# A four-layer graph kernel: the r and z gates accumulated in one PSUM bank, attention scores in two row tiles

**Trace summary.** How to read it: one execution, slowest core, us unless ns; L and a number is a source line. 1 busy time by engine, 2 the same in 40 slices (tenths; PEclk the granted TensorE clock), 3 DMA queues, 4 the chain that set the end, 5 groups by cost and what they waited for, 6 DMA issues and landing times.

```text
span 1494.6 us, 27313 instructions
## 1 busy us (share of the span) xinstructions
PE 1411.4 (94%) x8768; PEld 1194.3 (80%) x8768; DVE 1227.9 (82%) x3824; ACT 1037.6 (69%) x2716; POOL 567.2 (38%) x843
## 2 busy tenths in 40 slices
PE   4677999999999999999999999999999999999985
PEld 4556888888888888888888888888888888878864
DVE  5556898988889898888989888898988888897865
ACT  3464858677685867768596776859677685967643
POOL 2334253433425243342624434262444426242300
PEclk7889999999999999999999999999999999999998
DMA  5010101020110102011010201101020110101000
GB/s 151 15 29 15 29 12 47 1 58 1 30 29 15 43 1 57 1 29 29 15 43 1 58 1 29 29 15 43 1 57 2 29 30 15 30 1 43 1 15 14
DMA packets 41294, 39.90 MB, mean 27 GB/s; under 512 B 3776, under 2 KB 41152, under 8 KB 41152
## 3 DMA queue, kind: packets, MB, share of 16 engines
q1 hardware_dynamic: 41152, 38.16, 10.1%
HBM read 12.98 MB, written 8.39 MB: 14 GB/s over the span
## 4 chain that ended last, share of the span: by engine, by line
PE 86%; DVE 6%; ACT 4%; issue 2%; DMA 1%; POOL 1%; SPq 0%; ACTq 0%; DVEq 0%; POOLq 0%
PE GP L257 8%; PE GP L258 8%; PE GP L259 8%; PE MP L257 6%; PE MP L259 6%; PE MP L258 6%; PE GQ L257 6%; PE GQ L258 6%; PE GQ L259 6%; PE GP L956 5%; PE MP L1055 3%; PE MP L1063 2%; PE CP L257 2%; PE GQ L1127 2%; PE CP L1006 2%
## 5 line engine op out<-in xcount | busy, mean ns | idle before, releaser
L437 POOL TENSOR_TENSOR p<-p,prd 128x512 f32<-128x512 f32 x128 | 133.3, 1042 | 363.1 <-DVE prd L810 363.1
L542 ACT ACTIVATE p<-p,pnm 128x128 f32<-128x128 f32 x512 | 198.7, 396 | 9.7 <-DVE pnm L804 9.7
L257 PE MATMUL GP<-a_lo,w_hi 128*128 128x512 f32 x384 | 157.4, 410 | 0.0
L258 PE MATMUL GP<-a_hi,w_lo 128*128 128x512 f32 x384 | 151.7, 395 | 0.0
L259 PE MATMUL GP<-a_hi,w_hi 128*128 128x512 f32 x384 | 151.6, 395 | 0.0
L609 ACT ACTIVATE hv<-GP,bias_v 128x512 f32<-128x512 f32 x96 | 65.3, 680 | 86.5 <-PE GP L259 86.4
L800 DVE CUSTOM_DVE_ANT_0 p<-MP,mask 128x128 f32<-128x128 f32 x512 | 118.1, 286 | 2.1 <-issue 2.0
L386 POOL TENSOR_TENSOR cln_ve<-cln_mv,eps 128x2 f32<-128x2 f32 x64 | 26.8, 419 | 200.2 <-DVE cln_mv L711 200.2
L542 ACT ACTIVATION_READ_ACCUMULATOR p<-p,pnm 128x1 f32 x512 | 100.0, 195 | 0.0
L257 PE MATMUL CP<-w_lo,c_hi 128*128 128x256 f32 (+1 forms) x256 | 81.2, 317 | 17.6 <-DVE c_lo L730 16.2
L885 DVE TENSOR_TENSOR hv<-hv,ht 128x512 f32<-128x512 f32 x96 | 66.2, 689 | 31.1 <-ACT hv L609 31.1
(11 more groups left out here) (198 smaller groups left out, 4864.5 us busy)
## 6 DMA issues: line engine op xcount, KB each, us to landing
kd_both<-k_both SPq DMA_DIRECT2D x128, 128.0 KB, 2.6
xin<-in_x SPq DMA_DIRECT2D x16, 512.0 KB, 4.2
out<-hv SPq DMA_DIRECT2D x16, 512.0 KB, 2.9
p<-in_w SPq DMA_DIRECT2D x2, 256.0 KB, 4.6
p<-in_wqkv SPq DMA_DIRECT2D x2, 256.0 KB, 6.0
pt<-in_w SPq DMA_DIRECT2D x2, 256.0 KB, 3.3
hu<-in_w SPq DMA_DIRECT2D x2, 256.0 KB, 4.4
rt<-in_w SPq DMA_DIRECT2D x2, 256.0 KB, 5.0
```

The lines of the kernel that those rows point to most:

```text
L257: pe.matmul(dst, lhs[0], rhs[1], start=start, stop=False)
L258: pe.matmul(dst, lhs[1], rhs[0], start=False, stop=False)
L437: pool.tensor_tensor(p, p, prd[b % 2][:, block_heads(k_)].unsqueeze(2).to_broadcast((128, HB, N)), ALU.mult).then_inc(sc_norm, 1)
L542: last = act.activation(p[:, h_, :], p[:, h_, :], ACT.Exp, bias=pnm[b % 2][:, h_:h_ + 1], scale=SCALE, accum_out=pden[b % 2][:, h_:h_ + 1])
```

**Timings so far.**

| what | before |
|---|---|
| median of three runs | 1496.27 us |
| the profiled execution's own time | 1496.48 us |
| its span in the trace | 1494.6 us |
| TensorE (PE) busy | 1411.4 us, 94% |
| VectorE (DVE) busy | 1227.9 us, 82% |
| ScalarE (ACT) busy | 1037.6 us, 69% |
| GpSimd (POOL) busy | 567.2 us, 38% |
| PE's share of the chain that ended last | 86% |
| mean granted TensorE clock | 0.979 of full speed |

**Reference program.**

```python
# layer 2: 8 heads of 32 features
attn = jnp.einsum('bhnd,bhmd->bhnm', q, k) * scale
attn = jnp.where(attn_mask[None, None] == 0, -jnp.inf, attn)
attn = jax.nn.softmax(attn, axis=-1)
o = jnp.einsum('bhnm,bhmd->bhnd', attn, v)
...
# layer 3: three steps, a_in == a_out here, as both matrices are adj
z = jax.nn.sigmoid(_lin(av, w3_w, w3_b) + _lin(h, u3_w, u3_b))
r = jax.nn.sigmoid(_lin(av, w4_w, w4_b) + _lin(h, u3_w, u3_b))
hv = jnp.tanh(_lin(av, w5_w, w5_b) + _lin(r * h, u5_w, u5_b))
h = (1.0 - z) * h + z * hv
```

**Modification.** For the gates, h times U3 (`g_hu`) is left in its bank of GQ; W4 times a is added to it there for r; ScalarE reads r's tanh straight from the bank; then (W3 - W4) times a is added in the same bank, which gives z, and ScalarE reads z's tanh from it. The copy of h times U3 (`g_hucopy`) and the two sums on VectorE (`g_rsum`, `g_zsum`) are gone. z's matmuls wait for r's tanh; `g_v` no longer waits for r's sum. The result of a group has its own tile `res` and no longer lies in `hv`.

For the scores, each matmul over 128 rows and 512 columns becomes two over 64 rows and 256 columns, in the upper and the lower half of the array's rows, each with its own bank of MP. A graph's scores are one part instead of two. K is spread once per group by four DMAs instead of twice. All the order lists are new.

```diff
+            def spread_k(g):
+                if later(g):
+                    sp.wait_ge(sc_mm, scores(g, 0))
+                else:
+                    sp.wait_ge(k_zeros, 1)
+                sp.wait_ge(k_lo, KB * g + KB)
...
-                    sp.dma_start(dst[r, :, h, :, :], src[r, :, own, :]).then_inc(k_spread, 16)
+                    sp.dma_start(dst[r, :, h % 2, :, :], src[r, :, :, :]).then_inc(k_spread, 16)
...
-                act.wait_ge(r_sum, step(g, n) + 1)
-                act.activation(rt[:, k_, :, :], rt[:, k_, :, :], ACT.Tanh, bias=bias_r[:, k_:k_ + 1], scale=0.5).then_inc(r_tanh, 1)
+                act.wait_ge(r_mm, step(g, n) + 1)
+                act.activation(rt[:, k_, :, :], feat(GQ)[:, k_, :, :], ACT.Tanh, bias=bias_r[:, k_:k_ + 1], scale=0.5).then_inc(r_tanh, 1)
...
-            def score(g, n):
-                b, k_ = divmod(n, KB)
+            def score(g, b):
...
-                three(pe, MP[:, k_, :], (fhi[:, k_, b, :], flo[:, k_, b, :]),
-                      (kd_hi[:, k_, :, b % 2, :], kd_lo[:, k_, :, b % 2, :]), True, True).then_inc(sc_mm, 1)
+                halves = [slice(64 * t, 64 * t + 64) for t in range(2)]
+                for k_ in range(KB):
+                    cols = slice(k_ * 2 * N, k_ * 2 * N + 2 * N)
+                    for q_, kd, first, end in ((fhi, kd_lo, True, False), (flo, kd_hi, False, False),
+                                               (fhi, kd_hi, False, True)):
+                        for t, rows in enumerate(halves):
+                            last = pe.matmul(MP[:, t, cols], q_[rows, k_, b, :], kd[rows, k_, :, b, :], start=first, stop=end)
+                            if k_ == KB - 1 and end:
+                                last.then_inc(sc_mm, 1)
...
-                features(GQ, o, U3, hhi, hlo).then_inc(hu_mm, 1)
+                features(GQ, o, U3, hhi, hlo, stop=False).then_inc(hu_mm, 1)
...
-                features(GP, o, W4, ahi, alo).then_inc(r_mm, 1)
+                features(GQ, o, W4, ahi, alo, start=False).then_inc(r_mm, 1)
...
-                pe.wait_ge(hu_copied, step(g, n) + 1)
                 pe.wait_ge(a_lo, step(g, n - o) + KB)
-                features(GQ, o, W3, ahi, alo).then_inc(z_mm, 1)
+                pe.wait_ge(r_tanh, step(g, n) + 1)
+                features(GQ, o, W34, ahi, alo, start=False, again=True).then_inc(z_mm, 1)
...
-                pe.wait_ge(r_sum, step(g, n) + 1)
+                pe.wait_ge(a_lo, step(g, n - n % KB) + KB)
                 features(GP, n % KB, W5, ahi, alo, stop=False)
```

More of the change, by code:

```diff
@@ L40 @@
 TENSOR_ORDER = """
[L41 to L45, removed]
@@ L46 @@
-    g_turn.2+0 m_mix.3+1 g_a.4+0 g_turn.3+0 m_proj.0+1 g_a.5+0 m_proj.1+1 c_y.0+3 c_y.1+3 g_hu.4+0 g_r.4+0
-    g_hu.5+0 g_r.5+0 g_z.4+0 g_z.5+0 g_v.4+0 g_v.5+0 g_u5.4+0 g_u5.5+0 c_out0.0+3 m_x3t+1 g_a.0+1 g_a.1+1
-    g_turn.4+0 m_x2t.0+2 m_x2t.1+2 c_out0.1+3 g_turn.5+0 m_k.0+2 m_k.1+2 g_hu.0+1 m_v.0+2 m_v.1+2 m_q.0+2
+    g_turn.2+0 m_proj.0+1 m_proj.1+1 g_turn.3+0 g_a.4+0 c_y.1+3 g_a.5+0 g_hu.4+0 g_hu.5+0 g_r.4+0 g_r.5+0
+    g_z.4+0 g_z.5+0 c_out0.0+3 g_v.4+0 g_u5.4+0 g_v.5+0 g_u5.5+0 m_x3t+1 c_out0.1+3 g_a.0+1 m_x2t.0+2
@@ new lines @@
+    m_x2t.1+2 g_turn.4+0 g_a.1+1 g_turn.5+0 m_k.0+2 m_k.1+2 g_hu.0+1 m_v.0+2 m_v.1+2 m_q.0+2 m_q.1+2 g_r.0+1
+    g_hu.1+1 m_score.0+2 g_r.1+1 g_v.0+1 g_z.0+1 m_score.1+2 g_v.1+1 c_x1t.0+3 m_turn.0+2 c_x1t.1+3 g_u5.0+1
+    g_u5.1+1 m_turn.1+2 c_h.0+3 g_z.1+1 c_h.1+3 g_turn.0+1 m_mix.0+2 c_h.2+3 c_h.3+3 m_score.2+2 g_turn.1+1
+    g_a.2+1 m_turn.2+2 c_s2+3 g_hu.2+1 m_turn.3+2 g_a.3+1 m_mix.1+2 g_hu.3+1 m_score.3+2 g_r.2+1 c_et+3
+    g_r.3+1 c_hp.0+3 m_turn.4+2 c_hp.1+3 g_v.2+1 m_turn.5+2 g_v.3+1 m_mix.2+2 g_z.2+1 g_u5.2+1 m_turn.6+2
@@ L49 @@
+    m_turn.7+2 c_y.0+4 g_u5.3+1 m_mix.3+2 g_z.3+1
 """
 SCALAR_ORDER = """
[L51 to L59, removed]
@@ L60 @@
-    g_hucopy.4+1 c_yhi.1+4 c_norm1.0+3 g_rtanh.4+1 g_hucopy.5+1 m_norm0.1+2 g_rtanh.5+1 g_rhi.4+1 g_rhi.5+1
-    g_vtanh.4+1 g_ztanh.4+1 c_norm1.1+3 g_ztanh.5+1
+    m_khi.1+2 g_ahi.1+1 m_vcopy.0+2 m_vcopy.1+2 m_qhi.0+2 m_qhi.1+2 c_norm0.0+3 g_rtanh.0+1 g_norm+0
+    m_exp.0+2 g_rtanh.1+1 g_rhi.0+1 g_rhi.1+1 c_norm0.1+3 m_exp.1+2 c_x1hi.0+3 g_ztanh.0+1 c_x1hi.1+3
+    m_ptcopy.0+2 g_vtanh.0+1 m_exp.2+2 g_vtanh.1+1 m_ptcopy.1+2 g_ztanh.1+1 c_hcopy.0+3 g_hhi.0+1
+    c_hcopy.1+3 m_ohi.0+2 g_hncopy.0+1 g_hhi.1+1 c_hcopy.2+3 m_exp.3+2 c_hcopy.3+3 g_hncopy.1+1 m_exp.4+2
@@ new lines @@
+    m_ptcopy.2+2 m_ptcopy.3+2 g_ahi.2+1 g_ahi.3+1 m_ohi.1+2 c_exp+3 m_exp.5+2 g_rtanh.2+1 c_etcopy+3
+    m_exp.6+2 g_rtanh.3+1 g_rhi.2+1 m_ptcopy.4+2 g_rhi.3+1 c_eluexp.0+3 m_ptcopy.5+2 m_exp.7+2 m_ohi.2+2
+    c_eluexp.1+3 g_ztanh.2+1 g_vtanh.2+1 m_ptcopy.6+2 m_ptcopy.7+2 g_vtanh.3+1 m_ohi.3+2 g_ztanh.3+1
+    g_hncopy.2+1 g_hhi.2+1 c_yhi.0+4 g_hhi.3+1 g_hncopy.3+1 g_ahi.4+1 g_ahi.5+1 m_norm0.0+2 c_yhi.1+4
+    g_rtanh.4+1 g_rtanh.5+1 g_rhi.4+1 m_norm0.1+2 c_norm1.0+3 g_rhi.5+1 g_ztanh.4+1 g_vtanh.4+1 c_norm1.1+3
@@ L62 @@
+    g_ztanh.5+1 g_vtanh.5+1 m_ht+2 m_h0hi+2 m_x2hi.0+3 m_x2hi.1+3 g_ahi.0+2 m_khi.0+3
 """
 VECTOR_ORDER = """
[L64 to L72, removed]
@@ L73 @@
-    m_klo.0+3 m_klo.1+3 g_stats+1 g_alo.0+2 c_x1sum.0+4 c_stats.0+4 g_alo.1+2 c_x1sum.1+4 m_qlo.0+3
-    m_qlo.1+3 g_rsum.0+2
+    c_stats.0+3 c_x1sum.1+3 m_qlo.0+2 m_qlo.1+2 m_max.0+2 c_stats.1+3 g_rh.0+1 m_max.1+2 g_rh.1+1 g_rlo.0+1
+    m_prd.0+2 m_max.2+2 g_rlo.1+1 m_max.3+2 m_prd.1+2 c_x1lo.0+3 c_x1lo.1+3 g_update.0+1 g_update.1+1
+    m_olo.0+2 g_hlo.0+1 m_prd.2+2 g_hlo.1+1 m_max.4+2 m_prd.3+2 m_max.5+2 c_scores+3 g_alo.2+1 m_prd.4+2
+    m_olo.1+2 g_alo.3+1 c_erd+3 m_max.6+2 g_rh.2+1 m_prd.5+2 m_max.7+2 c_eluin.0+3 g_rh.3+1 m_prd.6+2
@@ new lines @@
+    g_rlo.2+1 c_eluin.1+3 g_rlo.3+1 c_eluout.0+3 m_prd.7+2 m_olo.2+2 c_stats.2+3 c_eluout.1+3 g_update.2+1
+    m_olo.3+2 g_update.3+1 m_obias.0+2 g_hlo.2+1 m_stats.0+2 g_hlo.3+1 m_obias.1+2 g_alo.4+1 g_alo.5+1
+    c_ylo.0+4 m_stats.1+2 c_stats.3+3 m_x3sum.0+2 g_rh.4+1 c_ylo.1+4 g_rh.5+1 g_rlo.4+1 m_stats.2+2
+    g_rlo.5+1 m_x3sum.1+2 m_stats.3+2 c_x1sum.0+4 m_norm1.0+2 m_norm1.1+2 g_update.4+1 g_update.5+1
+    m_x2lo.0+3 m_x2lo.1+3 m_h0lo+2 g_res+1 m_klo.0+3 m_klo.1+3 g_alo.0+2 g_alo.1+2 g_stats+1
@@ L75 @@
 """
 POOL_ORDER = """
-    m_pnorm.1+1 m_pnorm.2+1 m_pnorm.3+1 m_pnorm.4+1 m_pnorm.5+1 c_enorm+2 m_pnorm.6+1 m_pnorm.7+1 c_rstd.2+2
-    m_residual.0+1 m_rstd.0+1 m_residual.1+1 m_rstd.1+1 m_gamma.0+1 m_gamma.1+1 m_rstd.2+1 c_rstd.3+2
-    m_rstd.3+1 m_keep+1 c_xb+3 m_x2b+2 c_rstd.0+3 g_rstd+0 c_rstd.1+3 m_pnorm.0+2
+    c_rstd.3+2 m_gamma.1+1 m_rstd.2+1 m_rstd.3+1 g_rstd+0 c_rstd.0+3 m_x2b+2 m_keep+1 c_rstd.1+3 m_pnorm.0+2
+    m_pnorm.1+2 m_pnorm.2+2 m_pnorm.3+2 c_enorm+3 m_pnorm.4+2 m_pnorm.5+2 m_pnorm.6+2 m_pnorm.7+2 c_rstd.2+3
@@ L80 @@
+    c_xb+4 m_residual.0+2 m_rstd.0+2 m_residual.1+2 m_gamma.0+2 m_rstd.1+2
 """
-SYNC_ORDER = "m_spread.1+2 c_load+4 m_spread.0+3 g_store+1"
+SYNC_ORDER = "c_load+3 m_spread+2 g_store+0"
 AHEAD = 4
@@ L102, in gnn_stack @@
         W0, WQ, WK, WV, WP = (pair(n, [128, KB, D]) for n in ("w0", "wq", "wk", "wv", "wp"))
-        W3, W4, W5, U3, U5 = (pair(n, [128, KB, D]) for n in ("w3", "w4", "w5", "u3", "u5"))
+        W34, W4, W5, U3, U5 = (pair(n, [128, KB, D]) for n in ("w34", "w4", "w5", "u3", "u5"))
         W1 = pair("w1", [128, KB, D + 2])
@@ L136, in gnn_stack @@
         khi, klo = k_both[:, 0, :, :, :], k_both[:, 1, :, :, :]
-        kd_both = sb("kd_both", [128, 2, KB, HB, 2, N], F32R)
+        kd_both = sb("kd_both", [128, 2, KB, 2, G, N], F32R)
         kd_hi, kd_lo = kd_both[:, 0, :, :, :, :], kd_both[:, 1, :, :, :, :]
@@ L152, in gnn_stack @@
         ahi, alo = pair("a", [128, KB, G, N])
-        hu = sb("hu", [128, KB, G, N])
         rt = sb("rt", [128, KB, G, N])
@@ L157, in gnn_stack @@
         hv = sb("hv", [128, KB, G, N])
-        res = hv[:, :, :, :].rearrange("p k g n -> p (k g n)").rearrange("p (g d) -> p g d", g=G)
+        res = sb("res", [128, G, D])
         hn = sb("hn", [128, G, D])
@@ L219, in gnn_stack @@
         a_mm, a_hi, a_lo = sem("a_mm"), sem("a_hi"), sem("a_lo")
-        hu_mm, hu_copied = sem("hu_mm"), sem("hu_copied")
-        r_mm, r_sum, r_tanh, rh_done, rh_hi, rh_lo = (sem(n) for n in ("r_mm", "r_sum", "r_tanh", "rh_done", "rh_hi", "rh_lo"))
-        z_mm, z_sum, z_tanh = sem("z_mm"), sem("z_sum"), sem("z_tanh")
+        hu_mm = sem("hu_mm")
+        r_mm, r_tanh, rh_done, rh_hi, rh_lo = (sem(n) for n in ("r_mm", "r_tanh", "rh_done", "rh_hi", "rh_lo"))
+        z_mm, z_tanh = sem("z_mm"), sem("z_tanh")
         hv_mm, hv_tanh, hv_diff, hv_scaled, h_new = (sem(n) for n in ("hv_mm", "hv_tanh", "hv_diff", "hv_scaled", "h_new"))
@@ L253, in inner, with three @@
             return KB * (T - 1) * g + n
[L255 to L259, removed]
+        def three(pe, dst, lhs, rhs, start, stop, again=False):
+            pe.matmul(dst, lhs[0], rhs[1], start=start, stop=False, skip_group_check=again)
```

(74 more changed lines are left out.)

**Outcome.** New time over old: 0.9821, so faster.

The changed kernel takes 1468.72 us (median of four runs, 1468.35 to 1470.17), the kernel before 1495.58 us beside it: a ratio of 0.9821, 95% interval 0.9804 to 0.9838, or 26.9 us less. The profiled execution took 1468.72 us, its span is 1466.8 us.

A forecast was written before the change was run, and what follows sets the result against it. TensorE, busy 89.56 of 90 us, was taken as the limit. From 1496 us, 40 came off for the scores' row tiles and 4 for the drain, and 4 were added for waits: about 1456 us, range 1440 to 1482 us.

The forecast's parts named there:

- the size of the gain (40 us): Whole kernel: from 1496 us to about 1456 us; faster by over 0.2% was given a chance of 0.91.
- TensorE bounds the run: Steady state: TensorE, busy 89.56 of 90 us, is the limit, so only TensorE time shortens the run.
- the row tiles run side by side: Scores on TensorE: two row tiles run at once, so half of a group's 5.6 us goes.
- 2.2 to 2.8 us per group, 35 to 45 us: Scores on TensorE: gain from row tiles side by side, per group and over 16 groups.
- the gates' part moves no time by itself: Gates: as many TensorE matmuls of 512 columns as before; relief elsewhere gives slack and a few microseconds in the drain.
- The copies that go with the two sums: Gates: with VectorE's two sums, 65.1 and 63.8 us, as many copies of ScalarE go.
- The 2 to 5 us allowed for waits: TensorE: added time as z waits for r's tanh and a graph's scores need both banks free; 4 in the sum.
- The 4 us forecast for the drain: End of the run, where one group's chain runs alone: 4 us less.

**Why the prediction was nearly right.**

The main cause of the 27 us is that the two row tiles of the scores (matmuls over the upper and the lower 64 of the array's 128 rows) run side by side on TensorE, which was and is the limit. With only the split of the rows taken back (the same matmuls over all 128 rows) the kernel took 1489.73 us, 21 us more than the changed kernel. The prediction was 1456 us, within 1440 to 1482; 1468.72 us was measured. The way was right, the size of the gain (40 us) too large: 27 us came.

The gain lies in the steady groups. The same score matmul, ten groups apart, in the kernel before and then in the changed kernel:

```profile
229.13 0.40 PE L257 MATMUL MP<-kd_both,f_hi 128*128 128x512 f32 x1
1096.87 0.40 PE L257 MATMUL MP<-kd_both,f_hi 128*128 128x512 f32 x1
```

```profile
232.41 0.39 PE L1021 MATMUL MP<-kd_both,f_hi 64*128 64x256 f32 x2
1082.98 0.39 PE L1021 MATMUL MP<-kd_both,f_hi 64*128 64x256 f32 x2
```

A group takes 86.77 us before and 85.06 us after, 1.72 us less; times 16 that is 27.5 of the 27.8 us by which the span shrank. With all 128 rows it takes 86.39 us (233.78 to 1097.71 for ten groups), so 1.34 us of each group, 21 us in all, are the row tiles, and 0.38 us, 6 us in all, are something else.

- That TensorE bounds the run held: it was busy 89.56 of 90 us in a steady stretch, and 90.00 after the change.
- That the row tiles run side by side held: a pair (one tile in each half) starts 0.12 us after the pair before it. The step that was mis-sized is their term, "2.2 to 2.8 us per group, 35 to 45 us": it counted the pairs and not the visit, the run of row tiles between matmuls over the full array. A graph's scores cost 1.42 us with all 128 rows in use, 1.09 us as row tiles, and would cost 0.71 us without edges. At each change between full array and row tiles TensorE starts about 0.1 us late, and the first matmul in the new shape is followed about 0.1 us late: up to 0.38 us for a visit, some 24 us for 64 visits. So 0.33 us of 0.71 per graph were left, 21 us of 45.
- Part of this price stood in the trace of the kernel before, at the product of the attention weights with the values (the mix), whose tiles take 32 of the array's columns each. Its start and the full-array matmuls on either side:

```profile
865.37 0.40 PE L259 MATMUL GP<-a_hi,w_hi 128*128 128x512 f32 x1
865.69 0.64 PE L1063 MATMUL MP<-pt,vs 128*32 128x128 f32 x16
866.27 0.50 PE L257 MATMUL GQ<-a_lo,w_hi 128*128 128x512 f32 x1
866.61 0.40 PE L258 MATMUL GQ<-a_hi,w_lo 128*128 128x512 f32 x1
```

The way in takes 0.32 us and the first full-array matmul behind it 0.34, where 0.24 is usual. To judge how tiles run, the prediction read only the 0.64 us of these tiles and not the distances around them; these two delays alone, 0.18 us, are 12 us for 64 visits.

- The traces show where the edge comes from as far as this: within one shape a weight load is listed 0.23 us ahead of its matmul, under the matmul before it. At a change of shape it is listed with its matmul, on the way in after 0.37 us in which nothing in the profile holds it. That the lost load-ahead is the reason was read from the records, not tried by itself. That a visit costs and a pair does not was tried: with a graph's scores cut into two visits, the kernel took 1523.72 us, 55 us more. About 30 us of them are waits on VectorE; the other 24 fit 64 more visits at 0.38 us.
- The Trainium skill, in "TensorE: Matmul & The Clock Gate", section "The mechanism", gives the span of packed tiles as one matmul's time and some 4 ns for each tile more. Inside a visit the trace agrees (0.12 us a pair, as one matmul of 256 columns); the 0.38 us at the edges of a visit are not in that formula, and there the measurement decides.
- That the gates' part moves no time by itself held: alone, in the old lists, the kernel took 1498.35 us against 1495.04 us. The copies that go with the two sums were miscounted: one copy of 0.58 us goes for two sums, not as many. ScalarE is not the limit, so nothing hangs on it. The 2 to 5 us allowed for waits, as z's matmuls stand behind r's tanh and a graph's scores need both their banks free, didn't come: TensorE has no idle time in the steady stretch.
- The 4 us forecast for the drain didn't show: by the count of the groups above, start and end of the run together gained 0.3 us.
- Not forecast: some 5 us beside the row tiles (6 by the count of the groups). With all 128 rows in use the kernel still was 5 us faster than before (1489.73 against 1495.04 us), where the gates alone in the old lists were 3 us slower. TensorE's wait ahead of the mix, 8.0 us in the kernel before, is as large with the gates alone and with the scores alone in the old lists (8.0 and 8.5), and 1.5 us in the changed kernel and with all 128 rows: these 6.5 us go with the new lists. Whether the new lists need the slack of the gates' part for that wasn't tried, and stays open.
- So the nearness is in part luck. The row tiles gave 19 us less than the 40 and the drain 4 us less, but the 4 us of waits stayed away and the new lists gave 5 that nobody had counted.
- Nor was it forecast how much the lists matter to the row tiles. With the scores' part alone in the old lists the kernel took 1577.99 us when the joined scores stood where their later halves had been, as VectorE then waited 100.2 us for scores with the gates' work behind it in its list; and 1484.15 us when they stood earlier. Of these 94 us 62 were waits of TensorE, and 32 its busy time, with the granted clock down to its lower level behind the waits (0.958 of full speed over the run against 0.979). The old lists gave 10 of the 21 us at best of these two.

**What to carry to other kernels.**

Price row tiles by the visit, not by the matmul: here a change of shape and back cost 0.38 us, so six pairs gained 0.33 us, while a visit of three pairs took 0.74 us, no less than the 0.71 of its matmuls over all rows; put as many pairs as the banks allow into one visit. Look for the price of a visit in the trace at hand, wherever it already changes shape, by the distances of starts around the tiles and not by the tiles' own duration. Work taken off engines that were not the limit saved nothing alone here (it cost 3 us), so do not add such work to the sum. Joining two parts into one moves its result on the lists of the engines behind it, and where one of them works strictly in order, the part's place there can be worth more than the part's own gain: 94 us between two places here, 32 of them TensorE's busy time, with the granted clock down behind its waits.

**What was not expected of the hardware.**

Row tiles and full-array matmuls didn't follow each other seamlessly: 0.32 us instead of 0.24 us between the last full-array matmul's start and the first tile's, 0.22 us instead of 0.12 us after the first pair, 0.21 us instead of 0.12 us after the last, 0.33 us instead of 0.24 us after the first full-array matmul behind it. With full-array matmuls of 256 columns in the same place the distances were 0.23 us on either side and 0.24 us for two matmuls throughout. The column tiles of the mix show the way in and the last of these delays in the kernel before too: 0.32 and 0.34 us.

With the scores alone in the old lists and late, a wait of TensorE cost twice: behind an idle time of 1.89 us the granted clock fell to 0.50 of full speed for 3.4 us, and in that stretch matmuls of 256 columns started about 0.21 us apart in place of 0.12.
